# Three-pass down products from rows made in place in PSUM, and a routing sigmoid by tanh

### Which function is being tuned?

```python
gates = einsum('bsd,ed->bse', x, gate_w)
scores = sigmoid(gates)
_, inds = top_k(scores + expert_bias, 8)
selected = take_along_axis(scores, inds, axis=-1)
selected = selected / selected.sum(axis=-1, keepdims=True) * 2.826
combine = ...                        # selected, spread over the 16 experts
h = silu(einsum('bsd,eid->bsei', x, w_gate)) * einsum('bsd,eid->bsei', x, w_up)
ye = einsum('bsei,edi->bsed', h, w_down)
y = einsum('bsed,bse->bsd', ye, combine)
y = y + (silu(x @ shared_gate_w.T) * (x @ shared_up_w.T)) @ shared_down_w.T
```

### What does the change do?

The down weights are split into a high and a low part like the gate and up weights, so every down product is three passes. GpSimd multiplies the silu with the combine weight (`scaled`), VectorE multiplies this with the up product and writes the row back into the up product's own PSUM bank, ScalarE rounds it from there, and VectorE subtracts from there. The up bank is free for the net three later once the row is split. The down product follows three steps behind the gate, not four. The sigmoid of the routing is 0.5 * tanh(g / 2) + 0.5 and no longer 1 / (1 + exp(-g)). The diff, cut to its core:

```diff
-SPLITS = EXPERTS // 2
-SPLIT_RING = 4
+NET = 3
+SPLIT_RING = 6
...
-        nets_high = keep("nets_high", [P, NETS, 2, P], F32R)
-        nets_low = keep("nets_low", [P, NETS, 2, P], F32R)
-        nets_down = keep("nets_down", [P, NETS, P])
-
-        downs_high = keep("downs_high", [P, SPLITS, P], F32R)
-        downs_low = keep("downs_low", [P, SPLITS, P], F32R)
+        nets_high = keep("nets_high", [P, NETS, NET, P], F32R)
+        nets_low = keep("nets_low", [P, NETS, NET, P], F32R)
...
-def decay_gates(act, r, src, b):
+def halve_tanh(act, r, src, b):
 
     act.wait_ge(r.gates_ready, b + 1)
-    act.activation(r.decay[:].rearrange("p t e -> p (t e)"), src[:, 0:TILES * EXPERTS], ACT.Exp,
-                   scale=-1.0).then_inc(r.decayed, 1)
+    act.activation(r.tanh[:].rearrange("p t e -> p (t e)"), src[:, 0:TILES * EXPERTS], ACT.Tanh,
+                   scale=0.5).then_inc(r.tanh_ready, 1)
 
...
-        dve.wait_ge(r.decayed, b + 1)
-        dve.tensor_scalar(r.decay1[:], r.decay[:], 1.0, None, ALU.add)
-        dve.drain()
-        dve.reciprocal(r.score[:], r.decay1[:])
+        dve.wait_ge(r.tanh_ready, b + 1)
+        dve.tensor_scalar(r.score[:], r.tanh[:], 0.5, 0.5, ALU.mult, ALU.add)
...
-    LAG = 4
-    RING = 6
+    LAG = 3
...
-        COPY_Y, TURN_Y, SUM_Y, LN_OUT = 3, 5, 6, 13
+        COPY_Y, TURN_Y, SUM_Y, LN_OUT = 2, 4, 5, 13
...
-                        pool.wait_ge(gated_done, NETS * b + s + 1)
-                        db, n = before(s, RING)
+                        pool.wait_ge(silu_done, NETS * b + s + 1)
+                        db, n = before(s, UP_RING)
                         if not (first and db < 0):
-                            pool.wait_ge(down_done, NETS * (b + db) + n + 1)
-                        pool.tensor_tensor(hidden[:, s % RING, :], gated[:, s % UP_RING, :], r.weights[:, e, :],
-                                           ALU.mult).then_inc(hidden_done, 1)
+                            pool.wait_ge(hidden_done, NETS * (b + db) + n + 1)
+                        pool.tensor_tensor(scaled[:, s % UP_RING, :], silu[:, s % UP_RING, :], r.weights[:, e, :],
+                                           ALU.mult).then_inc(scaled_done, 1)
...
             def round_hidden(b, n, first):
-                j = n // 2
-                act.wait_ge(hidden_done, EXPERTS * b + n)
-                if j >= SPLIT_RING:
-                    act.wait_ge(down_done, NETS * b + n - 2 * SPLIT_RING + 1)
-                elif not first:
-                    act.wait_ge(down_done, NETS * (b - 1) + n + 2 * (SPLITS - SPLIT_RING) + 1)
-                act.copy(hidden_high[:, j % SPLIT_RING, :], hidden[:, n % RING, :]).then_inc(hidden_highs, 1)
+                act.wait_ge(hidden_done, NETS * b + n + 1)
+                db, m = before(n, SPLIT_RING)
+                if not (first and db < 0):
+                    act.wait_ge(down_done, NETS * (b + db) + m + 1)
+                act.copy(hidden_high[:, n % SPLIT_RING, :], ps_up[n % UP_RING][:]).then_inc(hidden_highs, 1)
...
-                            act.wait_ge(gated_done, NETS * (b + db) + n + 1)
+                            if n == 0:
+                                act.wait_ge(hidden_done, NETS * (b + db) + 1)
+                            else:
+                                act.wait_ge(scaled_done, EXPERTS * (b + db) + n)
...
-                    if splits(s):
-                        round_hidden(b, s - 2, first)
+                    if s > 0:
+                        round_hidden(b, s - 1, first)
...
             def split_hidden(b, n):
-                j = n // 2
-                dve.wait_ge(hidden_highs, SPLITS * b + j + 1)
-                dve.tensor_tensor(hidden_low[:, j % SPLIT_RING, :], hidden[:, n % RING, :],
-                                  hidden_high[:, j % SPLIT_RING, :].bitcast(F32), ALU.subtract
+                dve.wait_ge(hidden_highs, NETS * b + n + 1)
+                dve.tensor_tensor(hidden_low[:, n % SPLIT_RING, :], ps_up[n % UP_RING][:],
+                                  hidden_high[:, n % SPLIT_RING, :].bitcast(F32), ALU.subtract
                                   ).then_inc(hidden_split, 1)
 
-            def gate_up(b, s, first):
-                dve.wait_ge(silu_done, NETS * b + s + 1)
-                dve.wait_ge(up_ready, NETS * b + s + 1)
-                if s == 0:
-
-                    db, n = before(0, RING)
-                    if not first:
-                        dve.wait_ge(down_done, NETS * (b + db) + n + 1)
-                    dst = hidden[:, 0, :]
+            def weigh_up(b, n):
+
+                if n == 0:
+                    dve.wait_ge(silu_done, NETS * b + 1)
+                    src = silu[:, 0, :]
                 else:
-                    db, n = before(s, UP_RING)
-                    if n > 0 and not (first and db < 0):
-                        dve.wait_ge(hidden_done, EXPERTS * (b + db) + n)
-                    dst = gated[:, s % UP_RING, :]
-                dve.tensor_tensor(dst, silu[:, s % UP_RING, :], ps_up[s % UP_RING][:], ALU.mult).then_inc(gated_done, 1)
+                    dve.wait_ge(scaled_done, EXPERTS * b + n)
+                    src = scaled[:, n % UP_RING, :]
+                dve.wait_ge(up_ready, NETS * b + n + 1)
+                dve.tensor_tensor(ps_up[n % UP_RING][:], src, ps_up[n % UP_RING][:], ALU.mult
+                                  ).then_inc(hidden_done, 1)
 
             def body(b, first=False, last=False):
                 for s in range(STEPS):
-                    if s <= LAST:
-                        gate_up(b, s, first)
+                    if s > 1:
+                        split_hidden(b, s - 2)
+                    elif s == 0 and not first:
+                        split_hidden(b - 1, LAST)
+                    if s > 0:
+                        weigh_up(b, s - 1)
...
+            split_hidden(BATCHES - 1, LAST)
...
-                    pe.wait_ge(gated_done, NETS * (b + db) + n + 1)
+                    pe.wait_ge(hidden_split, NETS * (b + db) + n + 1)
...
             def down(b, n, first):
-                if n == 0:
-                    pe.wait_ge(gated_done, NETS * b + 1)
-                    if not first:
-                        pe.wait_ge(y_copied, b)
-                elif n % 2 == 1:
-                    j = n // 2
-                    high, low = hidden_high[:, j % SPLIT_RING, :], hidden_low[:, j % SPLIT_RING, :]
-                    pe.wait_ge(hidden_highs, SPLITS * b + j + 1)
-                    pe.matmul(ps_y[:], downs_low[:, j, :], high, start=False, stop=False)
-                    pe.matmul(ps_y[:], downs_high[:, j, :], high, start=False, stop=False)
-                    pe.wait_ge(hidden_split, SPLITS * b + j + 1)
-                    pe.matmul(ps_y[:], downs_high[:, j, :], low, start=False, stop=False).then_inc(down_done, 1)
-                    return
-                else:
-                    pe.wait_ge(hidden_done, EXPERTS * b + n)
-                pe.matmul(ps_y[:], nets_down[:, n, :], hidden[:, n % RING, :],
-                          start=n == 0, stop=n == LAST).then_inc(down_done, 1)
+                if n == 0 and not first:
+                    pe.wait_ge(y_copied, b)
+                high, low = hidden_high[:, n % SPLIT_RING, :], hidden_low[:, n % SPLIT_RING, :]
+                pe.wait_ge(hidden_highs, NETS * b + n + 1)
+                pe.matmul(ps_y[:], nets_low[:, n, 2, :], high, start=n == 0, stop=False)
+                pe.matmul(ps_y[:], nets_high[:, n, 2, :], high, start=False, stop=False)
+                pe.wait_ge(hidden_split, NETS * b + n + 1)
+                pe.matmul(ps_y[:], nets_high[:, n, 2, :], low, start=False, stop=n == LAST).then_inc(down_done, 1)
```

More of the change, by code:

```diff
@@ L162, in slot_loads, with build @@
     return DMA * 2 * (units - (g == 0))
-def build(nc, x, xT, w_qkv, w_unit, w_nets, w_downs, gate_wT, expert_bias, out):
+def build(nc, x, xT, w_qkv, w_unit, w_nets, gate_wT, expert_bias, out):
     q_rows = nc.dram_tensor("q_rows", [HEADS, ROWS, SEQ], F32).ap()
@@ L187, in build @@
         f = FirstNet(nc, whole, c)
[L188 to L191, removed]
+        attend = attention(nc, whole, r, c, f, stream, nets_high, nets_low, ident,
+                           x_tiles, xT, w_qkv, w_unit, w_nets, gate_wT, expert_bias, q_rows, k_rows)
+        feed = feed_forward(nc, whole, r, c, f, stream, nets_high, nets_low, ident, out_tiles)
         block = whole.enter_context(nc.Block())
@@ L245, in __init__ @@
         self.bias = sb("bias", [P, EXPERTS])
-        self.decay = sb("decay", [P, TILES, EXPERTS])
-        self.decay1 = sb("decay1", [P, TILES, EXPERTS])
+        self.tanh = sb("tanh", [P, TILES, EXPERTS])
         self.score = sb("score", [P, TILES, EXPERTS])
@@ L260, in __init__ @@
         self.consts_loaded = sem("consts_loaded")
-        self.downs_loaded = sem("downs_loaded")
-        self.downs_high_made = sem("downs_high_made")
-        self.downs_split = sem("downs_split")
```

(44 more changed lines are left out.)

### What did one profiled run look like?

One profiled execution on the slowest core, in us unless ns is written; L12 is line 12 of the kernel. 1 busy time (PEld: TensorE's weight loads), 2 busy tenths in 40 slices (PEclk: granted clock), 3 DMA queues, 4 the chain that ended last, 5 costly groups with the idle time before them and its releaser, 6 DMA issues.

```text
span 690.9 us, 13789 instructions
## 1 busy us (share of the span) xinstructions
PE 670.3 (97%) x3632; PEld 373.6 (54%) x3632; DVE 577.2 (84%) x1109; ACT 450.8 (65%) x860; POOL 359.9 (52%) x405
## 2 busy tenths in 40 slices
PE   7899999999999999999999999999999999999995
PEld 3333343443433443334335777777777777777773
DVE  7979999999999999999954777978788797978564
ACT  2277888888889898888897545445454545445431
POOL 3042533526335253344335867766766867766673
PEclk8579999999999999999999999999999999999998
DMA  5344242423324142251305041140606032150601
GB/s 166 105 155 139 93 157 67 142 69 102 114 84 133 61 137 79 84 161 32 113 3 225 21 197 50 56 205 0 260 0 259 1 144 116 37 222 0 261 0 31
DMA packets 33368, 73.98 MB, mean 107 GB/s; under 512 B 3616, under 2 KB 13088, under 8 KB 29120
## 3 DMA queue, kind: packets, MB, share of 16 engines
q1 hardware_dynamic: 32528, 71.46, 29.5%
q0 software_dynamic: 816, 2.23, 1.1%
HBM read 57.69 MB, written 15.47 MB: 106 GB/s over the span
## 4 chain that ended last, share of the span: by engine, by line
PE 84%; DVE 9%; issue 2%; POOL 2%; ACT 2%; DVEq 0%; POOLq 0%; ACTq 0%
PE ps_sum L1021 16%; PE ps_bank L1001 11%; PE ps_bank L1420 10%; PE ps_k L1454 9%; DVE maxima L921 8%; PE ps_k L1420 7%; PE ps_bank L1417 5%; PE ps_k L1008 5%; PE ps_k L1417 4%; PE ps_turned L1001 4%; PE ps_k L1450 2%; PE ps_k L1447 2%; PE ps_k L1448 2%; PE ps_turned L1049 1%; PE ps_bank L1049 1%
## 5 line engine op out<-in xcount | busy, mean ns | idle before, releaser
L875 ACT ACTIVATE probs<-ps_k 128x512 f32<-128x512 f32 x500 | 265.6, 604 | 46.1 <-PE ps_k L1008 43.3
L921 DVE TENSOR_REDUCE maxima<-ps_bank 128x1 f32<-128x512 f32 x384 | 245.5, 682 | 19.5 <-PE ps_bank L1001 13.1
L1262 POOL TENSOR_TENSOR hidden<-gated,weights 128x512 f32<-128x512 f32 x128 | 188.3, 1488 | 92.7 <-DVE gated L1371 82.3
L1008 PE MATMUL ps_k<-q_aug,k_aug 32*128 32x512 f32 x500 | 161.7, 491 | 0.6
L1001 PE MATMUL ps_bank<-k_aug,q_aug 32*128 32x512 f32 x384 | 138.2, 499 | 6.2 <-DVE maxima L921 4.7
L1021 PE MATMUL ps_sum<-probs,v_ones 128*32 128x512 f32 x1024 | 138.2, 612 | 0.3 <-ACT probs L875 0.3
L1001 PEld LDWEIGHTS ps_bank<-k_aug,q_aug 32*128 32x128 f32 x384 | 57.3, 191 | 108.9 <-DVE maxima L921 84.2
L732 POOL TENSOR_TENSOR shift<-shift_raw,ones 16x128 fp32r<-16x128 f32 x31 | 13.9, 447 | 186.4 <-ACT shift_raw L840 186.4
L1307 ACT ACTIVATE silu<-ps_k 128x512 f32<-128x512 f32 x64 | 38.3, 598 | 80.8 <-PE ps_k L1420 80.6
L921 DVE TENSOR_REDUCE maxima<-ps_turned 128x1 f32<-128x512 f32 x128 | 86.9, 679 | 2.2 <-PE ps_bank L1001 1.9
L1371 DVE TENSOR_TENSOR gated<-silu,ps_bank 128x512 f32<-128x512 f32 x80 | 53.6, 683 | 30.2 <-PE ps_bank L1420 16.5
(11 more groups left out here) (150 smaller groups left out, 939.9 us busy)
## 6 DMA issues: line engine op xcount, KB each, us to landing
weights<-combine_rows SPq DMA_DIRECT2D x32, 1024.0 KB, 7.8
k_aug<-k_rows SPq DMA_DIRECT2D x31, 256.0 KB, 2.6
q_aug<-q_rows SPq DMA_DIRECT2D x31, 256.0 KB, 3.0
q_rows<-qk_high SPq DMA_DIRECT2D x16, 256.0 KB, 2.9
k_rows<-qk_high SPq DMA_DIRECT2D x16, 256.0 KB, 3.1
net_raw<-w_nets POOLq DMA_DIRECT2D x17, 128.0 KB, 2.4
xT_sb<-xT SPq DMA_DIRECT2D x8, 256.0 KB, 2.9
q_rows<-qk_low SPq DMA_DIRECT2D x8, 256.0 KB, 3.0
```

The costliest lines, as they stand in the source:

```text
L875: act.activation(probs[:, t, h, :], score_slot(i, last)[:], ACT.Exp, scale=ATT_SCALE).then_inc(exp_done, 1)
L921: dve.tensor_reduce(maxima[:, parity, TILES * h + t:TILES * h + t + 1], bank("q", (i - UNIT * AHEAD) % SCORES)[:], AX_X, ALU.max).then_inc ...
L1008: return pe.matmul(score_slot(i, last)[:], k_aug[rows, g, t * P:(t + 1) * P], q_aug[rows, g, :], start=True, stop=True).then_inc(scores_k, 1)
L1262: pool.tensor_tensor(hidden[:, s % RING, :], gated[:, s % UP_RING, :], r.weights[:, e, :], ALU.mult).then_inc(hidden_done, 1)
```

### How long did it take before?

| quantity | value |
|---|---|
| time, median of 3 runs (lowest to highest) | 691.33 us (689.03 to 692.84) |
| span of the profiled execution | 690.9 us |
| TensorE matmul (PE) busy in the span | 670.3 us, 97% |
| VectorE (DVE) busy in the span | 577.2 us, 84% |
| ScalarE (ACT) busy in the span | 450.8 us, 65% |
| GpSimd (POOL) busy in the span | 359.9 us, 52% |
| feed-forward stretch from 395 to 675 us (280 us): PE busy | 280.00 us |
| the same stretch: DVE, ACT, POOL busy | 223.52, 134.38, 193.84 us |
| granted TensorE clock in that stretch, as a share of full | 1.00 |
| one batch on VectorE from 500.92 us on: rounding's remainder (`hidden_low`) | 7 x 1184 ns |
| the same: product of silu and up | 16 x about 682 ns |
| the same: the two normalisations (`x`, `result`) | 2.1 + 2.1 us |
| the same: row statistics and moments | 0.9 + 0.9 + 0.8 us |
| the same: `chosen`, the longest instruction of the routing | 1289 ns |
| ScalarE's rounding of `hidden`, mean | 615 ns |

### What did the forecast say?

The prediction took TensorE as the bound before and a VectorE-ScalarE loop plus up-bank stalls as the new cost: 679 us by the savings alone, 712 us with 23 added and 1.5 taken back; it set 708 us, range 680 to 728.

### What happened to the run time?

Slower: a run takes 4.1% more time than it did.

The changed kernel takes 720.38 us (718.91 to 721.03), 4.1% more than before (691.65 us, the median of four runs): ratio 1.0408, 95% interval 1.038 to 1.0437. The forecast was 708 us, within 680 to 728, and slower.

What follows compares the result with a forecast made beforehand.

Steps and rivals of the forecast that it cites:

- TensorE was the bound before: Feed-forward part before the change: TensorE busy 280.00 of 280.00 us, VectorE 223.52, one batch 39.0 us.
- three passes are cheaper: Even nets' down products: 0.69 us for three passes against 0.86, saving 1.5 us a batch, twelve over eight batches.
- The loop: VectorE multiply 0.69, ScalarE round 0.61, pitch 0.61, two hand-overs of 0.08: about 2.0 us a net against TensorE's 2.07.
- the empty waits: VectorE's waits for ScalarE in steps without other work: ten of 0.76 us within a 42.4 us batch.
- 13 us of other work: VectorE's normalisations, moments and routing: about 13 us a batch, counted in the 42.4 us batch.
- Other work fills the waits only where it stands: VectorE's other work fills waits for ScalarE only in its own steps, so a batch takes 42.4 us.
- The other way out: Rival: other work hides in the waits, three up banks cover the rest, TensorE stays bound: 679 us; faster given 0.30.
- The up banks held until the split: First three nets' rows hold the up banks until they are split, so TensorE stalls; no separate size given.
- The sum: Whole kernel: 23 us added in seven batches and 1.5 taken back in the last give 712 us.
- Seven batches were to lose 3.3 us each: Feed-forward batches: VectorE's loop and TensorE's stalls add about 3.3 us in each of seven batches, 23 in all.
- the last to give 1.5 back: Last batch: 1.5 us is taken back from the added time.
- The tanh off the path: Routing's sigmoid: two saved ScalarE table loads and the reciprocal lie off TensorE's path; no time gain counted.

### Why was the prediction right, and where its sizes were off?

**The main cause.** In the changed kernel VectorE multiplies a net's row into PSUM, ScalarE rounds it, and VectorE must subtract before its program lets it multiply the next row. The trace shows this loop at 1.94 us a net without other work, 0.65 of it VectorE's wait for ScalarE; VectorE's normalisations, moments and routing fill these waits in some steps, overflow them there, and leave the others empty. VectorE waits 7.0 us a batch for the rounding, a batch takes 42.8 us instead of 39.0, and the kernel 720.38 us instead of 691.65. When nothing but the place of VectorE's other work was changed, so that it filled more of the waits, the time fell by 17.8 us to 702.57, close to the 16 us that the loop's account gave in advance.

**TensorE was the bound before, and three passes are cheaper: right, and not seen in the time.** The forecast was 0.86 us for the full-precision product and 0.69 for the three passes that replace it; the passes measured 0.70. But TensorE was busy only 92% of the feed-forward stretch after the change, so the 1.5 us a batch that this saves did not shorten it.

**The loop: right in mechanism and nearly in size.** The forecast was that multiply, rounding and subtraction follow each other in VectorE's order at 2.0 us a net, and that a batch takes 42.4 us; measured 1.94 and 42.8. Part of this nearness is luck. The forecast's own terms for the loop (0.69, 0.61, 0.61 and two hand-overs of 0.08) add up to 2.07, not 2.0; by them the loop is as long as TensorE's nine passes of 0.23 a net. In the batch two misses nearly cancel: the empty waits came to 7.0 us instead of 7.6, and everything else on VectorE to 35.8 instead of 34.8. The forecast's 13 us of other work is more than the rows it named for it hold (8.1 us in the table); in the changed kernel this work was busy for 12.5 us a batch.

**Other work fills the waits only where it stands: right.** With the same instructions spread over more steps the time fell from 720.38 to 702.57 us. The other way out, that all of it would hide and the time be 679 us, did not come.

**The up banks held until the split: the stall was there, and it follows from the loop.** The forecast had TensorE stall on them, without a price. TensorE waited 2.5 us a batch for split rows. With the row written to SBUF and the bank free after the multiply, the time rose to 749.06 us: the loop stayed, the subtraction took 866 ns from SBUF instead of 691 from PSUM, and TensorE waited 2.9 us a batch for the same rows at the down products instead. Some of that rise, up to about 1.4 us a batch, goes with a lower granted clock in four of five middle batches.

**The terms that were mis-sized.** The sum gave 712 us and the forecast was set at 708, with no row for the difference; measured 720.4. Seven batches were to lose 3.3 us each and the last to give 1.5 back. Counted from VectorE's multiply of the shared net in one batch to that in the next, the traces show 6.0 us in the first batch (and 0.8 before it), 3.6 in the mean of the next six, and 0.2 back in the last, which took 46.3 us instead of 46.5. In the first batch TensorE waited 2.73 us at once for an up bank and then ran at the lower granted clock for some 3 us; the forecast had no term for either, and what each cost is not split. In the last batch the loop still runs at 1.94 us a net to its last net, and the last rows pass multiply, rounding and subtraction before their down products, so little of the 1.5 came back.

**The tanh off the path: right.** Alone on the kernel before it gave 691.57 us against 691.65. The trace of the changed kernel shows tanh at 520.12 us for 0.23 us and the next silu at 520.30, with no table load between them; in the kernel before, the exponential beside silu took two loads of 1283 ns a batch. The Trainium skill ("ScalarE: Activation LUTs", section "Table sets: the hidden batching unit") says that functions of one table set share one load; what this trace shows of tanh and silu agrees with that.

**What stays open.** Swapping multiply and subtract in VectorE's program does not settle it: with the multiply first the time was 724.17 us, since a bank then waits for the next net's gate, silu and GpSimd product (VectorE waited 7.7 us a batch for GpSimd). With the gate product also made one net earlier it was 708.3, and with the gate earlier but the old order 712.4; these two intervals overlap, so the share of the swap beside the earlier gate is not settled, and neither made TensorE the bound. Nor is the rest of the loss with the other work spread (1.5% above the kernel before) split into its parts; VectorE there still waits 23.2 / 5 = 4.6 us a batch for ScalarE, and the normalisation of the next batch's rows still takes 3.0 us in one step.

### What carries over to other kernels?

When a row passes from one engine to another and back within one in-order program, add up that round trip, 1.94 us here against TensorE's 2.07: a loop so close to the bound has no room for work that stands in only some of its steps. Before reordering such a loop, follow what else each buffer's release will then wait for: here the multiply moved ahead of the subtraction removed 7.0 us of waits a batch and put 7.7 us of others in their place. What spreading side work over the waits gives can be sized from the timeline in advance: 16 us expected here, 17.8 measured.

### What did the runs show of the hardware that was not expected?

VectorE's subtraction with one operand in PSUM took 691 ns in the changed kernel; between SBUF operands it took 1164 ns in the middle batches of the kernel before, and 866 when the weighted row was kept in SBUF and not in its PSUM bank. GpSimd's product, which ran beside it, went from 1499 ns in the kernel before to 1295 in the changed one. Which of the two grows differs from case to case: one subtraction that began at 504.67 us in the kernel before, ahead of GpSimd's product at 504.83, kept to 0.69 us while the product took 1.66. The Trainium skill ("SBUF — State Buffer", section "Who interferes with whom") says that a VectorE instruction with two SBUF inputs contends with a GpSimd instruction that reads SBUF, and one with at most one SBUF input does not, outside the two-port modes; these runs agree.

With VectorE's multiply moved ahead of its subtraction, the granted TensorE clock fell to its lower level (1.2 of 2.4 GHz) for a stretch after TensorE had waited 1.75 us for a bank. Busy time by windows of that run (time, engines, PEclk):

```profile
505.00:507.50 2.50, 0.75 (x4) 0.54 (x4) 2.50 (x6) 1.08 (x2) 1.55 (x3) 1.00 0.00 0
507.50:511.00 3.50, 3.50 (x12) 2.83 (x11) 2.50 (x4) 0.58 (x1) 1.27 (x1) 0.51 0.00 0
511.00:515.00 4.00, 4.00 (x20) 3.26 (x20) 2.54 (x10) 2.74 (x5) 1.72 (x2) 1.00 0.00 0
```

In the 3.5 us at 0.51 the matmuls of 512 columns came every 0.42 us (507.79 to 508.21) instead of 0.23. So a wait for a bank can cost more than its length. Not every such wait did: with the gate made a net earlier and the old order on VectorE, TensorE waited 1.59 us for a bank in its first batch and the clock stayed at 1.00.

The changed kernel has one such stretch too, in its first batch: TensorE's first matmul after the wait, then a window of its trace.

```profile
381.26 0.50 PE L1384 MATMUL ps_k<-x1T_high,nets_low 128*128 128x512 f32 x1 [2.73 <-DVE hidden_low L1321]
```

```profile
382.00:383.00 1.00, 1.00 (x4) 0.70 (x4) 0.54 (x1) 0.93 (x2) 0.92 (x3) 0.50 0.06 25
```

Its windows from 415 to 695 us show a granted clock of 1.00, so the loss of the middle batches is not of this kind.
